# A fused attention and LoRA layer on eight cores: the order of the first loads, of the ring loads, the token loads and wo's pieces

**Trace summary.** One profiled execution on the slowest core, in us unless ns is written; L12 is line 12 of the kernel. 1 busy time (PEld: TensorE's weight loads), 2 busy tenths in 40 slices (PEclk: granted clock), 3 DMA queues, 4 the chain that ended last, 5 costly groups with the idle time before them and its releaser, 6 DMA issues.

```text
span 1640.2 us, 31005 instructions; the slowest of 8 cores (1592.6 to 1640.2 us)
## 1 busy us (share of the span) xinstructions
PE 1405.7 (86%) x8836; PEld 736.4 (45%) x8836; DVE 903.1 (55%) x1860; ACT 699.1 (43%) x1428; POOL 398.6 (24%) x797
## 2 busy tenths in 40 slices
PE   2479799999999999979898999845899999999992
PEld 2234344444444444434455555432455555555541
DVE  4473334456564631435466777722566777677752
ACT  2464312222212124335455555532556666656531
POOL 0001202212222112012114444442111233333311
PEclk9789899999999999999999999956999999999995
DMA  9779846999998569579999999999899989988951
GB/s 268 256 225 253 174 96 165 158 167 183 186 198 175 124 191 333 148 157 175 194 183 187 187 194 184 197 224 240 162 184 196 189 189 197 176 184 177 171 138 61
DMA packets 509789, 305.22 MB, mean 186 GB/s; under 512 B 432528, under 2 KB 451984, under 8 KB 507312
## 3 DMA queue, kind: packets, MB, share of 16 engines
q1 hardware_dynamic: 455568, 171.74, 56.1%
q0 software_dynamic: 41376, 106.23, 24.9%
q10 hardware_dynamic: 12672, 25.17, 5.2%
HBM read 155.34 MB, written 65.60 MB: 135 GB/s over the span
## 4 chain that ended last, share of the span: by engine, by line
PE 34%; DMA 22%; SPq 21%; issue 10%; DVE 7%; ACT 5%; POOL 1%; DVEq 0%; ACTq 0%; POOLq 0%
SPq L1750 18%; PE ps_all L488 13%; PE ps_all L726 8%; DMA work<-work 8%; PE ps_all L592 3%; DMA xu<-wq 3%; PE ps_all L681 2%; DMA xu<-x_ext 2%; PE ps_all L645 2%; DMA kT_s<-work 2%; DVE stat L820 2%; DMA v_s<-work 2%; DMA work<-xu 2%; DMA w<-x_ext 2%; SPq L1867 1%
## 5 line engine op out<-in xcount | busy, mean ns | idle before, releaser
L488 PE MATMUL ps_all<-w,work 128*128 128x512 bf16 x2304 | 522.1, 385 | 5.3 <-ACT work L1165 3.1
L1030 DVE TENSOR_REDUCE nm<-ps_all 128x1 f32<-128x1024 f32 (+7 forms) x288 | 292.6, 1017 | 174.7 <-PE ps_all L656 157.2
L488 PEld LDWEIGHTS ps_all<-w,work 128*128 128x128 bf16 x2304 | 226.9, 99 | 283.0 <-issue 25.4
L1325 ACT ACTIVATE work<-ps_all,nm 128x1024 bf16<-128x1024 f32 (+7 forms) x224 | 215.7, 963 | 220.9 <-DVE nm L1030 192.8
L726 PE MATMUL ps_all<-w,work 128*128 128x512 bf16 x1152 | 292.0, 386 | 14.7 <-DVE work L907 7.4
L592 PE MATMUL ps_all<-w,work 128*128 128x512 bf16 x1152 | 278.3, 387 | 5.4 <-ACT work L1165 2.9
L681 PE MATMUL ps_all<-w,work 128*128 128x128 bf16 x1856 | 141.5, 223 | 64.8 <-POOL work L1595 31.4
L681 PEld LDWEIGHTS ps_all<-w,work 128*128 128x128 bf16 x1856 | 121.7, 100 | 104.2 <-issue 73.3
L592 PEld LDWEIGHTS ps_all<-w,work 128*128 128x128 bf16 x1152 | 108.7, 100 | 122.4 <-issue 15.0
L726 PEld LDWEIGHTS ps_all<-w,work 128*128 128x128 bf16 x1152 | 105.9, 99 | 121.4 <-issue 27.7
L820 DVE BATCH_NORM_STATS2 stat<-xu 128x6 f32<-128x512 f32 x192 | 128.6, 690 | 35.8 <-DMA xu<-x_ext 22.2
(11 more groups left out here) (90 smaller groups left out, 1451.1 us busy)
## 6 DMA issues: line engine op xcount, KB each, us to landing
tab<-x_ext SPq DMA_DIRECT2D x72, 256.0 KB, 4.6
y<-work POOLq DMA_DIRECT2D x72, 256.0 KB, 3.4
xu<-x_ext SPq DMA_DIRECT2D x15, 1024.0 KB, 6.8
xu<-wq SPq DMA_DIRECT2D x13, 1024.0 KB, 8.6
w<-wk ACTq DMA_DIRECT2D x12, 1024.0 KB, 8.0
w<-wv ACTq DMA_DIRECT2D x12, 1024.0 KB, 8.3
unT_s<-work POOLq DMA_DIRECT2D x18, 512.0 KB, 5.3
kT_s<-work POOLq DMA_DIRECT2D x72, 128.0 KB, 2.7
```

What stands on the lines that cost most here:

```text
L488: i = e.matmul(K.bank(kv_bank(r)), K.unT[t % G][:, c * 128:(c + 1) * 128], K.w(w, qd, c), start=(c == 0), stop=(c == NCH - 1))
L1030: e.reduce_max(K.nm[:, n % 4:n % 4 + 1], reg[:, 0:128 * len(kv)], axis=AX, negate=True).then_inc(S.a_max, 1)
L1325: e.activation(p[:, 0:w], K.ps[:, (n % 2) * 1024:(n % 2) * 1024 + w], AF.Exp, bias=K.nm[:, n % 4:n % 4 + 1], accum_out=K.sums[:, n % 16:n ...
```

**Starting point.**

| what | value |
|---|---|
| time, median of 3 | 1641.81 us |
| profiled execution, its own time and its span | 1641.73 us, 1640.2 us |
| spans of cores 0 to 7 | 1630.6, 1600.3, 1640.2, 1592.6, 1621.0, 1613.8, 1623.8, 1612.4 us |
| TensorE, VectorE, ScalarE, GpSimd busy on core 2 | 1405.7, 903.1, 699.1, 398.6 us |
| first two slices of 41 us (of 40) | 268 and 256 GB/s |
| HBM traffic of core 2 over the span | 135 GB/s |

**Computes.**

```python
x = x + 0.5 * ffn(layernorm(x), gate_w, lora_A, lora_B)   # top 2 of 8 experts, rank 16 each
x = x + attn(layernorm(x), wq, wk, wv, wo)                # 16 heads of 128, rotary, window 1024, causal
x = x + 0.5 * ffn(layernorm(x), gate_w, lora_A, lora_B)
# x: 4 x 4096 x 2048 float32, weights 2048 x 2048 float32
```

**Patch.** Tile 2 is loaded behind the first piece of wk, and the masks behind tile 3; tile 4 waits for one cast more. The even cores' plan of ring loads takes one tile at a time where it took up to two. The normalised tokens of a tile come as one load of 512 KB where there were four of 128 KB. The pieces of wo are issued from head 3 of the last tile but one to head 0 of the second pass's second tile, where they were issued from head 4 to head 0 of the third tile.

```diff
--- before.py
+++ after.py
@@ -585,7 +585,7 @@
         if i == 0:
             e.wait_ge(S.cast_qa, 2 * k + 2)
             e.wait_ge(S.cast_qd, 2 * k + 2)
-        e.wait_ge(K.ld_un[i % 2], 64 * (i // 2 + 1))
+        e.wait_ge(K.ld_un[i % 2], 16 * (i // 2 + 1))
         if g >= 2:
             e.wait_ge(S.q_ev, g - 1)
     for c in range(c0, c1):
@@ -1626,12 +1626,13 @@
 def ring_loads(R):
 
 
-    m, plan = R.OFF + 2, []
+
+    m, plan, most = R.OFF + 2, [], 2 if R.OFF else 1
     for a in range(2 * R.NQ):
         b = a + 2
         need = R.OFF + b if b < R.NQ else R.NT + R.OFF + b - R.NQ
         now = []
-        while m < 2 * R.NT and release(R, m) < a and (len(now) < 2 or m <= need):
+        while m < 2 * R.NT and release(R, m) < a and (len(now) < most or m <= need):
             now.append(m)
             m += 1
         plan.append(now)
@@ -1679,10 +1680,10 @@
                 pool_st_o(e, K, 2 * a - 2)
             if a == R.NQ - 2 and h == 7:
                 pool_tmp(e, K, R)
-            if a == R.NQ - 2 and h in (4, 6):
-                load_wo(e, K, R, h // 2 - 2)
-            if a == R.NQ - 1 and h % 2 == 0:
-                load_wo(e, K, R, 2 + h // 2)
+            if a == R.NQ - 2 and h in (3, 5, 7):
+                load_wo(e, K, R, h // 2 - 1)
+            if a == R.NQ - 1 and h < 6:
+                load_wo(e, K, R, 3 + h)
 
 
 def pool_st_y(e, K, R, i, s):
@@ -1726,11 +1727,9 @@
                     pool_v_load(e, K, R, m)
             if h == 5 and i == 0:
                 pool_st_o(e, K, 2 * R.NQ - 2)
-            if i == 0 and h % 2 == 0:
-                load_wo(e, K, R, 6 + h // 2)
-            if i == 1 and h in (0, 2, 4, 6, 7):
-                load_wo(e, K, R, 10 + (h + 1) // 2)
-            if i == 2 and h == 0:
+            if i == 0 and h < 6:
+                load_wo(e, K, R, 9 + h)
+            if i == 1 and h == 0:
                 load_wo(e, K, R, 15)
             if h == 1 and i == 1:
                 pool_oT(e, K, R, 0)
@@ -1797,16 +1796,17 @@
     e.dma_start(out=K.xu[0][:], in_=K.xd[0]).then_inc(S.ld_x0, 16)
     e.dma_start(out=K.id_sb[:], in_=K.idd[:]).then_inc(S.ld_id, 16)
     e.dma_start(out=K.xu[1][:], in_=K.xd[1]).then_inc(S.ld_x1, 16)
+    e.wait_ge(S.ld_x0, 16)
+    load_piece(e, K, 0)
+    sp_xw(e, K, 2)
+    for j in range(1, 4):
+        load_piece(e, K, j)
+    e.wait_ge(S.ld_s3, 16)
+    sp_xw(e, K, 3)
     for dst, src in ((K.mc_sb, K.mcd), (K.sel_sb, K.seld),
                      (K.mwt_sb, K.mwtd), (K.mct_sb, K.mctd)):
         e.dma_start(out=dst[:], in_=src[:]).then_inc(S.ld_cst, 16)
-    e.wait_ge(S.ld_x0, 16)
-    for j in range(4):
-        load_piece(e, K, j)
-    sp_xw(e, K, 2)
-    e.wait_ge(S.ld_s3, 16)
-    sp_xw(e, K, 3)
-    e.wait_ge(S.cast_w, 3)
+    e.wait_ge(S.cast_w, 4)
     sp_xw(e, K, 4)
     for d in range(G):
         if d == 4:
@@ -1854,7 +1854,7 @@
                     "(c p) w -> p c w", p=128)).then_inc(K.ld_wq[b], 16)
 
 
-def sp_un_load(e, K, R, i, qd):
+def sp_un_load(e, K, R, i):
 
     S = K.S
     if i >= 2:
@@ -1864,8 +1864,7 @@
     else:
         e.wait_ge(S.t_xn, 16 * (R.NT - G))
     e.wait_ge(K.st_un[(R.OFF + i) % G], 16 * (i // G + 1))
-    e.dma_start(out=K.unTB[i % 2][:, qd * 512:(qd + 1) * 512],
-                in_=K.unTs[i][:, qd * 512:(qd + 1) * 512]).then_inc(K.ld_un[i % 2], 16)
+    e.dma_start(out=K.unTB[i % 2], in_=K.unTs[i]).then_inc(K.ld_un[i % 2], 16)
 
 
 def sp_q(e, K, R, i, qd):
@@ -1917,12 +1916,10 @@
 
 def sp_phase_b1(e, K, R):
     S = K.S
-    for qd in range(4):
-        sp_un_load(e, K, R, 0, qd)
+    sp_un_load(e, K, R, 0)
     for j in range(2, NCH):
         sp_wq(e, K, R, j)
-    for qd in range(4):
-        sp_un_load(e, K, R, 1, qd)
+    sp_un_load(e, K, R, 1)
     e.wait_ge(S.kv_mm, 8 * R.NT)
     for qd in range(4):
         sp_q(e, K, R, 0, qd)
@@ -1933,9 +1930,8 @@
             if h == 0 and a >= 1:
                 sp_q(e, K, R, a, 3)
                 sp_o1(e, K, 2 * a - 2)
-            if h < 3 and a + 2 < R.NQ:
-                for qd in ((0,), (1, 2), (3,))[h]:
-                    sp_un_load(e, K, R, a + 2, qd)
+            if h == 1 and a + 2 < R.NQ:
+                sp_un_load(e, K, R, a + 2)
             if h in (2, 4, 6) and q:
                 sp_q(e, K, R, a + 1, h // 2 - 1)
             if h == 3 and a >= 1:
```

**Forecast.** The prediction took transfers to bound the start and the change of passes, where TensorE is starved. Start 4 us, ring loads 4.6 us and tokens with a smoother first pass 1 us summed to 9.6 us: 1632 us, range 1616 to 1648.

**Effect.** Faster: a run takes 1.6% less time than it did.

With the change the kernel took 1615.06 us, the median of 4 runs (1613.93 to 1616.76), against 1642.03 us before, a ratio of 0.984 with a 95% interval of 0.9817 to 0.9862: 27 us less, where 9.6 were forecast. The spans of the even cores (0, 2, 4, 6) fell from 1630.6, 1640.2, 1621.0 and 1623.8 us to 1604.9, 1612.4, 1608.9 and 1600.7, a mean of 1628.9 to 1606.7; those of the odd ones went from a mean of 1604.8 to 1600.2.

The account below looks back on a forecast made before the run.

Parts of the forecast that it names:

- the token load and a smoother first pass: First pass: tokens as one load and a smoother first pass, together worth 1 us.
- The start: Before the first K unit: tile 2 about 12 us earlier, later weight pieces delayed; 4 us counted in the end.
- The change of passes: Between the passes: bounded by transfers, their sum counting and not their order; 1.05 MB less at 230 GB/s, 4.6 us.
- way to the other side: Six wo pieces in one tile delay attention transposes, 7.1 us in each of three tiles: 10 us lost, 1652 us; slower 0.12.
- The ring loads: Even cores, change of passes: key and value loads fall from eight each to six each, 4.6 us.

**Why the gain was nearly three times what was forecast.**

**The main cause, and the step that failed: four instructions for the tokens became one, in a queue that hardly rests.** The prediction gave the token load and a smoother first pass 1 us together and no reason for it; the bytes are the same. The first pass alone became 13.4 us shorter on the mean of the even cores (366.3 to 352.9, about half of the 27 us) and 7.5 on that of the odd ones. With the four loads alone put back the kernel took 1640.52 us, a ratio to the kernel before of 0.9997 (0.9952 to 1.0043), so nothing was left of the gain in time. That run lost 11.9 us in the first pass and 4.0 in the change of passes (means of the even cores); another 6.9 us of its loss lie ahead of the first exponential and are not the tokens'. Over nine kernels profiled on three chips the first pass tells them apart without overlap: in the six with one token instruction a tile it took 350.3 to 357.2 us on the even cores and 277.2 to 282.7 on the odd ones, in the three with four plain instructions (before, the four loads put back, three tiny transfers beside one load) 364.8 to 369.2 and 286.4 to 289.4. And the waits of TensorE there for the transposes of the softmax weights, direct or through GpSimd's mask, go with it: 33.8, 33.2 and 31.5 us on the mean even core in these three, 20.0 to 24.1 us in the six (33.8 before, 24.1 with the change). What the prediction missed shows in SyncE's queue of the kernel before, core 2:

```profile
883.46 0.47 SPq L1867 DMA_DIRECT2D work<-unT_s  x1
884.08 1.23 SPq L1750 DMA_TRANSPOSE work<-xu  x1
885.46 1.00 SPq L1867 DMA_DIRECT2D work<-unT_s  x2
886.61 1.35 SPq L1750 DMA_TRANSPOSE work<-xu  x1
888.11 0.47 SPq L1867 DMA_DIRECT2D work<-unT_s  x1
888.73 8.34 SPq L1750 DMA_TRANSPOSE work<-work  x6
```

and after:

```profile
884.14 0.48 SPq L1867 DMA_DIRECT2D work<-unT_s  x1
884.77 2.77 SPq L1749 DMA_TRANSPOSE work<-work  x2
887.69 2.48 SPq L1749 DMA_TRANSPOSE work<-xu  x1
```

Start and length leave 0.13 to 0.16 us between one instruction and the next. Over tiles 2 to 15 of the kernel before (326.6 us on core 2) the queue's instructions took 286.1 us and the short gaps between them 36.6 us: 99%. After the change it is 99% again (287.9 and 30.7 of 321.5 us), since the transposes take more of it, so a full queue alone doesn't prove that it sets the pace. A plain load costs 0.48 us and its gap 0.15, so the three extra ones took 1.9 us of a tile of 23.3 us, ahead of the transposes that TensorE waits for. Two runs show that the number of instructions is the cause and not the runs of 1 KB (contiguous pieces) that came with the four loads: one load in runs of 1 KB kept the gain (first pass 356.4 us on the even cores), and one load with three transfers of 4 KB beside it lost it (369.2 us, against 366.3 before and 352.9 with the change). Whether such an instruction costs its time in SyncE's queue or as a fixed price of each transfer in the transfer engines was not separated; the same tiny transfers issued from another queue would tell. The Trainium skill, "DMA: Bandwidth & Descriptors", section "Rules for kernel authors", says that spreading transfers over issuing engines brings no bandwidth and only saves the sequencer's issue time. No run here spread them, but three more instructions of 4 KB a tile cost the first pass 12.8 us against the kernel with one load of 1 KB runs on the same chip.

Not all of the 1.9 us a tile came back: the first pass became 13.4 us shorter over 16 tiles, 0.84 us each, and the second tile alone gave 5.8 us of it (22.6 to 16.8 us on the mean of the even cores). Tiles 2 to 15 gave 7.1 us, 0.5 us each. In the steady tiles the transposes grew longer in the queue as the loads left, from a mean of 1.32 to 1.42 us each on core 2, while the DMA share rose from 0.96 to 0.99. TensorE was busy 91% of the time there before and 93% after. The transfer engines or TensorE may be the next limit; no run here isolates that. The second tile before, core 2, SyncE's queue:

```profile
697.90 1.84 SPq L1867 DMA_DIRECT2D work<-unT_s  x1
699.89 1.18 SPq L1750 DMA_TRANSPOSE work<-xu  x1
701.23 0.94 SPq L1867 DMA_DIRECT2D work<-unT_s  x2
702.32 1.17 SPq L1750 DMA_TRANSPOSE work<-work  x1
```

and TensorE's timeline there:

```profile
703.78 0.27 PE L681 MATMUL ps_all<-w,work 128*128 128x128 bf16 x2 [2.91 <-DMA work<-xu]
```

TensorE waited 2.91 us for the transpose that had stood behind a token load of 1.84 us. After the change its longest wait in that tile was 0.86 us.

**The start: right in kind, too small by half.** The prediction counted 12 us earlier for tile 2 (VectorE got it 11.8 us earlier on core 2) but only 4 us in the end, because later pieces of the weights would take the rest. They did not. The first K unit was evicted 8.1 us earlier on the mean of the even cores, and the stretch from there to the end of phase A stayed as it was (589.1 and 590.5 us), so 8.0 us of it stood at the first exponential. With the start put back alone the ratio to before was 0.9915, against 0.984. The same stretch took 586.9 to 595.6 us in kernels with the same start on two chips, so 8.0 us is a rough size.

**The change of passes: a second wrong step.** The prediction said that the stretch is bounded by transfers, "so their sum counts, not their order", and took 4.6 us for ring loads that leave it. Six left on core 2, and the stretch became 2.8 us longer on the even cores and 12.8 us on the odd ones, whose ring loads never changed. With wo's pieces spread as before and all else changed it took 135.9 us on the even cores, 7.8 us less than with the change, and the kernel ran in 1610.57 us. The order counts because the attention waits for single transposes: among six pieces of wo in one tile of an odd core transposes landed 15.5 us after their issue, among three pieces 5.9 us. TensorE waited 23.0 us for them and the mask behind them there instead of 5.4 (core 1), and that tile took 40.6 us on the mean of the odd cores instead of 24.7 before and 23.9 with the pieces spread. The prediction had this as its way to the other side: 7.1 us lost in each of three tiles, 21.3 us in all, which would have left 11.7 us lost on balance and not the 10 that it wrote. The loss came mostly in that one tile of the odd cores, and it did not outweigh the gains. On the odd cores the longer change of passes took most of what the first pass and the start had won: they were 15.5 us ahead at the last tile but one and 4.6 us at the end.

**The ring loads: nothing where they were counted.** The prediction's 4.6 us were for loading one tile at a time on the even cores. With the plan of two tiles put back alone, the first pass took 352.6 us and the change of passes 144.6 us there, as with the change (352.9 and 143.7). The plan does go with 3.5 us at the end of the program (below). The kernel with it put back took 1626.79 us; whether the rest of the distance to 1615 us is the plan's or the chip's is open.

**The slowest core.** The forecast was a sum along one core. The mean even core gained 22.2 us, the slowest one 27.8 (1640.2 to 1612.4 us), since the even cores ended closer together. In 17 runs of the kernel before on another chip the slowest core stood 0.9 to 11.4 us above the even cores' mean, 6.4 us on average, and in the four runs with the change 5.7 to 9.0 us. So the 11.3 us of the profiled run before is at the edge of a scatter that the kernel has by itself, and these 5.6 us can't be called the change's. For the same reason the parts don't add up: leaving out the token load, the start and the ring plan cost 25.5, 13.4 and 11.7 us against the full change and leaving out the denser pieces gained 4.5, 46 us together where the whole gave 27. What one kernel alone took on another chip is no share of the gain; the stages are the better measure.

**What to carry to other kernels.**

Where one queue issues both the transfers that an engine waits for and others, count its instructions and not only its bytes: put their lengths and the short gaps end to end in the timeline, and if they fill the stretch, try to merge plain loads. It may pay less than the queue time saved (here 0.84 us of 1.9 a tile), and a few tiny transfers added beside a merged load tell instructions from bytes. A transfer-bound stretch is still sensitive to order when small urgent transfers share the engines with large ones that nobody waits for yet; spread the large ones. And a load moved ahead at the start is worth all of its lead when the stage behind it keeps its length; compare that length, don't assume it.

**What the runs showed of the hardware.**

In the tiles shown an instruction in SyncE's queue cost about the same for 4 KB as for 512 KB (0.32 to 0.56 us and 0.44 to 0.49 us), and a transpose at least 1.17 us, with a gap of 0.13 to 0.16 us behind each in the kernels before and after. Transposes of the softmax weights landed 5.9 us (median) after their issue beside three pieces of 512 KB in a tile of 20.5 us, and 15.5 us after it beside six in one of 40.0 us.

The end of the program takes time, and not always the same. Core 0 before (span 1630.6 us), its last stores:

```profile
1615.55 1.16 POOL L1691 DMA_DIRECT2D y<-work  x2 [4.05 <-DVE work L907]
```

and after (span 1604.9 us):

```profile
1594.09 1.14 POOL L1692 DMA_DIRECT2D y<-work  x2 [4.95 <-DVE work L907]
```

The last stores landed some 2.2 us after their issue in both, but the span ran on for 13.9 us before (1630.6 less 1616.7) and 9.7 us after. On the even cores all three kernels with the ring plan of two tiles show 13.9 to 14.8 us between the issue and the end, all six with one tile 9.7 to 11.0 us; the odd cores, whose instructions of the ring never changed, show 11.0 to 12.0 us throughout. What runs there is not in the trace, and why it goes with the plan was not tried.
